# Four buffers per expert load, the gate folded into the experts, a tree of adds for the gathered rows, and three chunks of the shared expert moved beside the gathers

## The diff under test

- `shared_expert` runs chunks 0, 1, 2, 3 and 7; chunks 4, 5 and 6 are run at the start of `rope_attention`, with their weights and their normalised rows loaded again into parts of the two score rows (`row`), which stand unused there.
- In `experts` the rows x, w1/w3 and w2 have four buffers each, so loads are issued four to six experts ahead instead of two to four. The other buffers, y among them, stay at two.
- The gate is multiplied into the experts' output rows when these are scaled, one instruction in place of the other on VectorE, and no longer into the sum of the gathered rows.
- The sum of the eight gathered rows is three adds (of 4, 2 and 1 rows of 256) in place of one reduction over a strided view.

```diff
+SHARED_HERE = (0, 1, 2, 3, NC - 1)
+SHARED_LATER = (4, 5, 6)
...
                     for m in range(2):
-                        rows = xres[:, c * TC + 2 * m:c * TC + 2 * m + 2, :]
+                        at = SHARED_HERE[c] * TC + 2 * m
+                        rows = xres[:, at:at + 2, :]
                         dve.wait_ge(down_summed, 2 * c + m + 1)
...
-                for c in range(NC - 2):
-                    add_shared(c)
-                    multiply(c + 2)
-                add_shared(NC - 2)
-                add_shared(NC - 1)
+                for i in range(len(SHARED_HERE) - 2):
+                    add_shared(i)
+                    multiply(i + 2)
+                add_shared(len(SHARED_HERE) - 2)
...
+        DEEP = 4
+        w1w3 = [sb(f"w1w3{i}", [P, 2, KD, F]) for i in range(DEEP)]
+        w2 = [sb(f"w2{i}", [P, D]) for i in range(DEEP)]
+        x = [sb(f"x{i}", [P, CT, PAY]) for i in range(DEEP)]
         xT = [sb(f"xT{i}", [P, KD, CAP]) for i in range(2)]
         wrow = [sb(f"wrow{i}", [P, CT]) for i in range(2)]
         gate = [sb(f"gate{i}", [P, CAP]) for i in range(2)]
...
+        def at(t, i):
+            return DEEP * t + i, t + i // DEEP, i % DEEP
+
         def run(eng, turn, first, last):
 
-            turn(0, 0, 0)
-            turn(1, 0, 1)
-            first(0, 0, 0)
-            with eng.Fori(0, E // 2 - 1) as t:
-                turn(2 * t + 2, t + 1, 0)
-                first(2 * t + 1, t, 1)
-                last(2 * t, t, 0)
-                turn(2 * t + 3, t + 1, 1)
-                first(2 * t + 2, t + 1, 0)
-                last(2 * t + 1, t, 1)
-            first(E - 1, E // 2 - 1, 1)
-            last(E - 2, E // 2 - 1, 0)
-            last(E - 1, E // 2 - 1, 1)
+            turn(*at(0, 0))
+            turn(*at(0, 1))
+            first(*at(0, 0))
+            with eng.Fori(0, E // DEEP - 1) as t:
+                for i in range(DEEP):
+                    turn(*at(t, i + 2))
+                    first(*at(t, i + 1))
+                    last(*at(t, i))
+            t = E // DEEP - 1
+            for i in range(DEEP - 2):
+                turn(*at(t, i + 2))
+                first(*at(t, i + 1))
+                last(*at(t, i))
+            first(*at(t, DEEP - 1))
+            last(*at(t, DEEP - 2))
+            last(*at(t, DEEP - 1))
...
-                def iteration(e, i):
+                def iteration(t, i):
+                    e = DEEP * t + i
                     more = lambda d: not isinstance(e, int) or e + d < E
-                    if more(4):
+                    if more(DEEP + 2):
 
                         hold(sp, xT_summed, e + 3, sp_passed)
                         hold(sp, w_picked, e + 3, sp_passed)
-                        load_x(e + 4, i)
-                    if more(3):
+                        load_x(e + DEEP + 2, (i + 2) % DEEP)
+                    if more(DEEP + 1):
                         hold(sp, h_summed, e + 2, sp_passed)
-                        load_w13(e + 3, 1 - i)
-                    if more(2):
+                        load_w13(e + DEEP + 1, (i + 1) % DEEP)
+                    if more(DEEP):
                         hold(sp, y_summed, CT * (e + 1), sp_passed)
-                        load_w2(e + 2, i)
+                        load_w2(e + DEEP, i)
 
                     hold(sp, y_copied, CT * (e + 2), sp_passed)
-                    sp.dma_start(y_rows[bass.ds(e * CAP, CAP), :].rearrange("(c p) d -> p c d", p=P), y[i][:, :, :]
-                                 ).then_inc(y_stored[i], 16)
-
-                for i in range(2):
+                    sp.dma_start(y_rows[bass.ds(e * CAP, CAP), :].rearrange("(c p) d -> p c d", p=P), y[i % 2][:, :, :]
+                                 ).then_inc(y_stored[i % 2], 16)
...
-                    dve.wait_ge(y_stored[i], 16 * t)
+                    dve.wait_ge(y_stored[i % 2], 16 * (DEEP // 2 * t + i // 2))
                     dve.wait_ge(y_summed, CT * (e + 1))
                     for c in range(CT):
-                        dve.tensor_scalar(y[i][:, c, :], psY[i][:, c, :], wrow[i][:, c:c + 1], None,
-                                          ALU.mult).then_inc(y_copied, 1)
-
-                pick(0, 0, 0)
-                pick(1, 0, 1)
-                multiply(0, 0, 0)
-                with dve.Fori(0, E // 2 - 1) as t:
-                    multiply(2 * t + 1, t, 1)
-                    scale(2 * t, t, 0)
-                    pick(2 * t + 2, t + 1, 0)
-                    multiply(2 * t + 2, t + 1, 0)
-                    scale(2 * t + 1, t, 1)
-                    pick(2 * t + 3, t + 1, 1)
-                multiply(E - 1, E // 2 - 1, 1)
-                scale(E - 2, E // 2 - 1, 0)
-                scale(E - 1, E // 2 - 1, 1)
+                        dve.scalar_tensor_tensor(out=y[i % 2][:, c, :], in0=psY[i % 2][:, c, :],
+                                                 scalar=wrow[i % 2][:, c:c + 1], in1=mod[:, GB, :],
+                                                 op0=ALU.mult, op1=ALU.mult).then_inc(y_copied, 1)
...
+def rope_attention(nc, xres, slots, y_rows, mod_before, mod, ident, w_blocks, cos_t, sin_t, hT_rows, w_gate, w_up, w_down):
...
+        KF = FS // P
+        at = 2 * CH
+        wg, wu, wd = (row[0][:, at + n * KD * FS:at + (n + 1) * KD * FS].rearrange("p (k n) -> p k n", k=KD) for n in range(3))
+        gate = row[0][:, 5 * CH:7 * CH].rearrange("p (b n) -> p b n", b=KF)
+        part2 = [row[0][:, 7 * CH + i * D:7 * CH + (i + 1) * D] for i in range(2)]
+        hs = [row[1][:, (2 + 2 * i) * CH:(4 + 2 * i) * CH].rearrange("p (k n) -> p k n", k=KD) for i in range(2)]
+        actT = row[1][:, 6 * CH:8 * CH].rearrange("p (b n) -> p b n", b=KF)
+        (sw_loaded, gu_summed, gated, act_done, down_summed, down_read) = (
+            sem(n) for n in "sw_loaded gu_summed gated act_done down_summed down_read".split())
+        sh_loaded = [sem(f"sh_loaded{i}") for i in range(2)]
...
+                def load_h(i):
+                    at = SHARED_LATER[i] * CH
+                    sp.dma_start(hs[i % 2], hT_rows[:, :, at:at + CH]).then_inc(sh_loaded[i % 2], 16)
+                load_h(0)
+                for to, src in ((wg, w_gate), (wu, w_up), (wd, w_down)):
+                    sp.dma_start(to, src.rearrange("(k p) n -> p k n", p=P)).then_inc(sw_loaded, 16)
+                load_h(1)
                 sp.dma_start(w[:, :, :, :], w_blocks).then_inc(w_loaded, 16)
                 for c in range(NC):
 
                         sp.wait_ge(ab_read, NAB * c)
                     for buf, src in ((cos, cos_t), (sin, sin_t)):
                         sp.dma_start(buf[:, :, :], src[:, :, c * CH:(c + 1) * CH]).then_inc(t_loaded, 16)
+                    if c == 0:
+                        for i in range(2, len(SHARED_LATER)):
+                            sp.wait_ge(gu_summed, KF * (i - 1))
+                            load_h(i)
...
+                def gate_up(i):
+                    pe.wait_ge(sh_loaded[i % 2], 16 * (i // 2 + 1))
+                    for b in range(KF):
+                        if i:
+                            pe.wait_ge(act_done, KF * (i - 1) + b + 1)
+                        for to, ps in ((wg, psS[b]), (wu, psT[b])):
+                            for k in range(KD):
+                                mm = pe.matmul(ps[:, :], to[:, k, b * P:(b + 1) * P], hs[i % 2][:, k, :],
+                                               start=(k == 0), stop=(k == KD - 1))
+                        mm.then_inc(gu_summed, 1)
+
+                def down(i, tiles=range(TC)):
+                    pe.wait_ge(act_done, KF * (i + 1))
+                    for j in tiles:
+                        if i or j >= 2:
+                            pe.wait_ge(down_read, TC * i + j - 1)
+                        for k in range(KF):
+                            mm = pe.matmul(psO[j % 2][:, :], actT[:, k, j * P:(j + 1) * P], wd[:, k, :],
+                                           start=(k == 0), stop=(k == KF - 1))
+                        mm.then_inc(down_summed, 1)
+
+                pe.wait_ge(sw_loaded, 48)
+                gate_up(0)
+                for i in range(1, len(SHARED_LATER)):
+                    gate_up(i)
+                    down(i - 1)
+                down(len(SHARED_LATER) - 1, range(2))
                 pe.wait_ge(w_loaded, 16)
                 turn_h(0)
+                down(len(SHARED_LATER) - 1, range(2, TC))
...
+                for i in range(len(SHARED_LATER)):
+                    act.wait_ge(act_done, KF * i)
+                    for b in range(KF):
+                        act.wait_ge(gu_summed, KF * i + b + 1)
+                        act.activation(gate[:, b, :], psS[b][:, :], ACT.Silu).then_inc(gated, 1)
...
                 def sum_rows(n):
                     dve.wait_ge(gathered[n % 2], 16 * TOPK * (n // 2 + 1))
-                    dve.tensor_reduce(total[n % 2][:, :], rows[n % 2][:, :, :].rearrange("p k d -> p d k"), AX,
```

(68 more changed lines are left out.)

36 lines of the change are left out of this document (25 added, 11 removed).

## What the kernel has to compute

```python
# mixture of experts: E=64 experts, K=8 per token, F=128, shared expert of width 256
topk_idx, topk_w = _route(x, gate_weight, e_bias)
xe = zeros((E, CAP, H)).at[sorted_e, pos].set(tok_sorted, mode='drop')       # CAP = 256
h = silu(einsum('ech,efh->ecf', xe, w1)) * einsum('ech,efh->ecf', xe, w3)
ye = einsum('ecf,ehf->ech', h, w2)
vals = where((pos < CAP)[:, None], ye[sorted_e, minimum(pos, CAP - 1)], 0.0)
out = segment_sum(vals * flat_w[:, None], flat_t, num_segments=T)
shared = silu(x @ shared_gate.T) * (x @ shared_up.T) @ shared_down.T
moe = out + shared
# block: x = x + gate * moe   (gate: a row of 256, the same for all tokens)
# then layernorm, scale and shift, per-head q, k, v, rope, causal softmax over 4096, one head of 256
```

## Baseline

| stage | from, to (us) | PE busy | DVE busy | POOL busy | granted clock | DMA share |
|---|---|---|---|---|---|---|
| `shared_expert` | 2909 to 3028 | 98.7 | 57.0 | 32.9 | 0.90 | 0.13 |
| `experts` | 3028 to 3318 | 231.6 | 91.9 | 0.0 | 0.95 | 0.69 |
| start of `rope_attention`, to its first tile | 3318 to 3402 | 14.1 | 41.9 | 52.5 | 0.61 | 0.37 |
| first tiles | 3402 to 3460 | 27.8 | 39.1 | 34.5 | 0.69 | 0.31 |
| | 3460 to 3600 | 107.6 | 111.8 | 69.7 | 0.91 | 0.27 |
| | 3600 to 3930 | 308.6 | 226.7 | 97.9 | 0.97 | 0.16 |

### One profiled run, no edit

The page is one execution under the profiler, slowest core; times in us unless marked ns, Lnnn a source line. Parts: engine busy times, 40 slices in busy tenths (PEclk is TensorE's granted clock), DMA queues, the critical chain, the costliest instruction groups (busy, mean ns, idle before and its releaser), DMA issues. The chain is left out here.

```text
span 5162.3 us, 101254 instructions
## 1 busy us (share of the span) xinstructions
PE 4681.8 (91%) x39032; PEld 2403.0 (47%) x39032; DVE 4057.1 (79%) x5031; ACT 3071.8 (60%) x5309; POOL 1114.2 (22%) x1152
## 2 busy tenths in 40 slices
PE   5589999999999999999999888547899969999998
PEld 3233333333333333333333456425566646666666
DVE  4499999999999999999998233377765448788787
ACT  1158888888888888888888512112222225555554
POOL 0000012102121021211212210254320004444443
PEclk8679999999999999999999989879999979999999
DMA  5736545354443534444342137632110031111010
GB/s 181 165 87 156 137 75 114 67 90 90 80 81 71 89 72 89 78 75 85 67 86 53 33 107 224 202 95 79 60 55 4 11 125 31 28 27 29 25 29 17
DMA packets 242778, 421.66 MB, mean 82 GB/s; under 512 B 42569, under 2 KB 147034, under 8 KB 242256
## 3 DMA queue, kind: packets, MB, share of 16 engines
q1 hardware_dynamic: 195504, 341.87, 30.1%
q0 software_dynamic: 30048, 66.76, 4.1%
q10 hardware_dynamic: 16896, 8.39, 0.7%
HBM read 324.51 MB, written 129.17 MB: 88 GB/s over the span
## 5 line engine op out<-in xcount | busy, mean ns | idle before, releaser
L1100 DVE TENSOR_REDUCE attn_mpart<-attn_ps_max 128x2 f32<-128x1024 f32 x2048 | 2450.0, 1221 | 100.6 <-PE attn_ps_max L1154 95.0
L837 ACT ACTIVATE attn_probs<-attn_ps_exp 128x512 f32<-128x512 f32 x4096 | 2226.7, 595 | 315.0 <-PE attn_ps_exp L1170 231.4
L1154 PE MATMUL attn_ps_max<-attn_keys,attn_quer 54*128 54x512 f32 x4096 | 1481.4, 458 | 69.9 <-DMA attn_keys<-k_laid 37.9
L1170 PE MATMUL attn_ps_exp<-attn_quer,attn_keys 54*128 54x512 f32 x4096 | 1504.2, 447 | 0.2 <-ACT attn_probs L837 0.2
L1185 PE MATMUL attn_ps_out<-attn_probs,attn_vals 128*32 128x256 f32 x16384 | 1310.1, 391 | 9.8 <-ACT route_o L842 9.2
L1170 PEld LDWEIGHTS attn_ps_exp<-attn_quer,attn_keys 54*128 54x128 f32 x4096 | 616.2, 185 | 836.2 <-ACT attn_probs L837 781.4
L1185 PEld LDWEIGHTS attn_ps_out<-attn_probs,attn_vals 128*32 128x32 f32 x16384 | 323.4, 108 | 750.3 <-issue 394.9
L1154 PEld LDWEIGHTS attn_ps_max<-attn_keys,attn_quer 54*128 54x128 f32 x4096 | 591.7, 188 | 119.3 <-DVE attn_mpart L1100 75.9
L1724 POOL DMA_INDIRECT ra_rows<-y_rows,slots x256 | 252.8, 987 | 300.8 <-DVE ra_total L1892 227.0
L577 POOL DMA_INDIRECT x_rows<-route_pay,route_now x256 | 252.0, 984 | 299.9 <-DMA x_rows<-route_pay,route_now 213.0
L1856 ACT ACTIVATE ra_row<-ra_psS 128x512 f32<-128x512 f32 x112 | 66.9, 597 | 360.9 <-PE ra_psS L1777 360.9
(11 more groups left out here) (390 smaller groups left out, 5346.8 us busy)
## 6 DMA issues: line engine op xcount, KB each, us to landing
attn_keys<-k_laid SPq DMA_DIRECT2D x256, 256.0 KB
attn_vals<-v_aug SPq DMA_DIRECT2D x128, 512.0 KB, 7.7
attn_keys<-k_laid SPq DMA_DIRECT2D x256, 128.0 KB
x_rows<-attn_zeros POOLq DMA_DIRECT2D x16, 1280.0 KB, 6.2
exp_x<-x_rows SPq DMA_DIRECT2D x64, 320.0 KB
exp_w1w<-in_w SPq DMA_DIRECT2D x64, 256.0 KB
y_rows<-exp_y SPq DMA_DIRECT2D x64, 256.0 KB
attn_keys<-k_laid SPq DMA_DIRECT2D x256, 48.0 KB
```

The lines of the kernel that those rows point to most:

```text
L837: act.activation(probs[k % 2][:, j, :], ps_exp[bank_of(g, n)][:, :], ACT.Exp).then_inc(exp_done, 1)
L1100: dve.tensor_reduce(mpart[i][:, kb, TC * pair + tile::TC * NPR], ps_max[buffer][:, :, :], AX, ALU.max).then_inc(unit_read, 1)
L1154: mm = pe.matmul(ps_max[buffer][:, h, :], quer[at % NG][half(h), pair, tile * P:(tile + 1) * P], keys[at % 2][half(h), pair, kb * CH:(kb + ...
L1170: pe.matmul(ps_exp[bank_of(g, n)][:, :], keys[g % 2][half(h), pair, k * P:(k + 1) * P], quer[g][half(h), pair, :], start=True, stop=True). ...
```

## Measured

The kernel now needs 1.5% less time.

The changed kernel took 5066.65 us (median of 4 runs, 5062.81 to 5070.14), the kernel before 5146.03 us on the same chip: a ratio of 0.9846, 95% interval 0.9829 to 0.9863, 79.4 us less. The profiled execution has a span of 5066.1 us.

A forecast was written before the change was run, and what follows sets the result against it. Each of three stages has its own limit: the last scatter, TensorE's waits for loads, and gathers, TensorE or VectorE in the rope attention. Gains 23 + 42 + 6 = 71 us from 5146 give 5075 us, range 5055 to 5103.

The forecast's parts named there:

- The shared expert's stage: Three chunks fewer take 34 us off TensorE, but the last scatter then ends the stage: gain 23 us.
- The experts: TensorE waits 43.3 us for rows and 7.3 us for w1/w3; buffers four deep gain 42 of 50.6 us.
- the waits that I counted: In the experts, TensorE's waits for loads: 43.3 us for rows and 7.3 us for w1/w3, 50.6 us in all.
- The first chunk of the rope attention: Three moved chunks (34 us) nearly fit beside 40 us of gathers, delaying the first tile by about 4 us.
- The shorter sum: In the rope attention, tree and absent gate save 1.7 us per tile; 10 of 54 us counted, stage net 6.

The follow-up runs named there:

- second comparison: The changed kernel, unchanged, timed again beside the kernel before on another chip: 5060.54 us, ratio 0.9817 (0.9794 to 0.984).

## Review

### Why the prediction was right

The predicted time was 5075 us, a gain of 71; 79.4 us were measured (5066.65 us, within the range of 5055 to 5103), 86.7 between the medians of a second comparison. The main cause is the deeper buffering of the experts' loads, 38 us: with two buffers for rows and weights again that stage took 279.0 us instead of 241.0. Moving three chunks of the shared expert gave about 20 net, and the shorter sum of the gathered rows 24. The three stages were predicted to gain 23, 42 and 6 us; in single traces they gained about 24 to 27, 38 and 24. So the forecast was about 15 us short of the 85 to 86 that the three stages show in the traces: 18 too few in the rope attention, 4 too many in the experts. That it lies within 8 us of the first comparison is in part that comparison's scatter.

- The shared expert's stage: predicted 23 us, because it would end with the last scatter and not with TensorE. Right: it took 92.4 to 93.6 us against 117.1 to 119.2, about 25 less, with TensorE done at 2986.1 us, the last scatter issued at 2993.20 and the experts' first load at 2999.05. The 2 us above the prediction fit the last scatter, which, counted from the stage's start, was issued 3.1 us sooner than before (87.7 us against 90.8).
- The experts: predicted 42 of the 50.6 us that TensorE waited for loads in the first trace; 38 us came. The size was near for a wrong reason, so part of it is luck. I kept back 8 us because the DMA engines would be busy for 0.83 of the time (0.81, if 42 us are gained and not all 50.6); the share did come to 0.83, but it was not what held the stage. What stopped the gain was the output: with only two buffers for y, VectorE waited 108.5 us for their stores, a wait that did not exist before: each store was issued about 2.5 us after its rows were ready, behind three loads in SyncE's order, and took 3.5 us to land. With four output buffers as well the stage took 206.2 us, with TensorE busy for all of a 60 us stretch and the DMA engines at 0.99 to 1.00. With four output buffers but two for loads it took 281.0 us, so the stores became the limit only when the loads had ceased to be. And the trace that I read (289.9 us) was 11.5 us longer than a second trace of the same kernel (278.4 us); its granted clock was 0.91 and 0.94 in parts, and TensorE's own work took 7.6 of these 11.5 us more.
- Beyond the waits that I counted: 50.6 us of waiting was not the ceiling. With both buffers deep the stage lost 72 us (278.4 to 206.2). Of these, 27 are the busy time of the same 1024 matmuls, which fell from 224.0 to 197.1 us; that they overlap better once they follow each other without gaps is my reading, and no run tests it by itself. A sum of waits named in a profile is no upper bound of what their removal gives.
- The first chunk of the rope attention: predicted that the moved chunks would delay the first tile by 4 us. With all eight chunks early again the first tile's output came 3.7 us sooner (91.0 against 94.8 us from the stage's start, 92.8 in a second trace) and the whole stage was 5 us shorter (762.7 against 767.6, where the same code took 766.0 to 771.0 in five traces). Right in direction, and in size within that scatter.
- The shorter sum: this is the term that failed in size. I counted 10 of the 54 us that VectorE is spared (1.7 us for each of 32 tiles), on the ground that it paces few tiles; undoing reduction and gate together cost 24 us (791.7 against 767.6). The reduction alone cost 15; the gate alone 9 in its trace, of which 3.9 came with a granted clock of 0.72 in one stretch where the changed kernel had 0.89. Tiles 4 to 10 alone gave 10 us (1.5 of the 1.7 us each), and I had missed that the gain goes on in later chunks in three steps of about 3 us, at tiles 13, 18 and 22, once per chunk, where VectorE prepares the next chunk. About half of the steps at tiles 13 and 18 came with a lower TensorE clock in the slower version (0.90 against 1.00 and 0.91 against 0.95). After tile 22 nothing is won.
- That the gate is free in the experts was assumed without a price: the fused instruction took 479 ns, as the plain one had.

### What to carry to other kernels

When one set of buffers is made deeper, ask which other set the same loop uses, and what its wait will be at the new pace: here two output buffers that nobody waited for at 4.4 us per expert cost 35 us once the loads stopped being the limit. Look at the issuing queue's order too: here every store stood behind three loads, and whether issuing it first would have done without more buffers was not tried. An engine that is busy for 60 to 75% of a stage can still hold it at a few places; find those by comparing when each tile ends in two versions, not by its share. And look at the granted clock of a stage, and at how much it scatters between traces of the same code, before taking its length from one trace.

### What the runs showed of the hardware

- The experts' mixture of loads and stores, in packets of about 1.2 KB (39.05 MB in 33022 packets in 120 us), filled the 16 DMA engines at 325 GB/s. The Trainium skill, DMA: Bandwidth & Descriptors, "Bandwidth", gives 341 GB/s for one load of 1 MB and 425 for one of 16 MB; this mixed stream stayed below both.
- An add reduction over rows 1 KB apart took 3662 ns for 2048 elements, 1.79 ns each. Maximum reductions over contiguous rows in the changed kernel took:

```profile
L2035 DVE TENSOR_REDUCE ra_part<-ra_row 128x1 f32<-128x512 f32 x8 | 5.5, 686 | 0.3
L2035 DVE TENSOR_REDUCE ra_part<-ra_row 128x1 f32<-128x128 f32 x8 | 2.3, 286 | 0.3
```

  That is 400 ns for 384 elements more, 1.04 ns each, so the time per element of one length (1.34 ns at 512) holds a fixed part. As an estimate from these two rows, 2048 contiguous elements would take 2.3 us, about what the three adds took, and the strided view 1.4 us more. Stride, operation and size were not tried apart.
- With the same code and the same waits for loads the experts' stage ran at a granted clock of 0.91 and 0.94 in parts in one trace of the kernel before and at 1.00 in another, and took 11.5 us more; the rope attention's stage of the changed kernel scattered by 5 us with the clock between single tiles. What makes it fall in one run and not in another stays open.
